# Loading the adapter's factors ahead of the dense weight, and the convolution's small parameters behind the first layer

### What is the reference?

```python
def cond(x, language_ids, W, Wr, A, B):
    base = einsum('btd,od->bto', x, W)                # dense, 512x512
    logits = einsum('btd,ed->bte', x, Wr) + bias      # 8 experts, top 2 kept
    gates = ...                                       # softmax of the top 2
    h = einsum('btd,erd->bter', x, A)                 # 8 experts x rank 16 = 128 rows
    return base + 2.0 * einsum('bter,bte,eor->bto', h, gates, B)

x = x + mamba2(cond(x, ...), in_proj_w, conv_w, conv_b, dt_bias, A_log, D, norm_weight, out_proj_w)
x = x + ffn(cond2(x, ...), rmsnorm_weight, Wg, Wu, Wd)   # int8 quantised products
```

### What does the change do?

On the SyncE queue `cat` and `cbt` are issued right after `xT`, ahead of the four quarters of `cwt`. On TensorE the low-rank product follows the logits, and the 14 keep-awake products follow it; the second factor's products open the four accumulation groups, and the dense products, all of them, close them. On ScalarE's queue `cw` and `cb` are issued after ScalarE's copies of `hT`, and `dcol` and `ncol` after the logarithm of the `dt` part.

```diff
             sy.dma_start(xT[:], x_t).then_inc(x_loaded, 16)
+            sy.dma_start(cat_[:], cond_at).then_inc(cat_loaded, 16)
+            sy.dma_start(cbt[:], cond_bt).then_inc(cbt_loaded, 16)
             for k in range(KT):
                 sy.dma_start(cwt[:, k, :], cond_wt[:, k, :]).then_inc(cwt_loaded[k], 16)
-                if k == 1:
-                    sy.dma_start(cat_[:], cond_at).then_inc(cat_loaded, 16)
-            sy.dma_start(cbt[:], cond_bt).then_inc(cbt_loaded, 16)
             sy.dma_start(wdt[:], in_wdt).then_inc(wdt_loaded, 16)
...
             act.dma_start(hrow[1:2, :], row_of(a_log)).then_inc(head_loaded, 16)
-            act.dma_start(cw[:], conv_w).then_inc(conv_loaded, 16)
-            act.dma_start(cb[:], conv_b).then_inc(conv_loaded, 16)
-            act.dma_start(dcol[:], d_col).then_inc(par_loaded, 16)
-            act.dma_start(ncol[:], norm_col).then_inc(par_loaded, 16)
             act.wait_ge(route, 4)
...
                 A(hT[:, o, :], psC[o][:, 0:SEQ], ACT.Copy).then_inc(h_kept[0], 1)
+            act.dma_start(cw[:], conv_w).then_inc(conv_loaded, 16)
+            act.dma_start(cb[:], conv_b).then_inc(conv_loaded, 16)
...
             A(lg[:], ex[:], ACT.Ln, bias=ones[:, 0:1]).then_inc(dt_act, 1)
+            act.dma_start(dcol[:], d_col).then_inc(par_loaded, 16)
+            act.dma_start(ncol[:], norm_col).then_inc(par_loaded, 16)
             act.wait_ge(conv_loaded, CONV_LOADS)
...
-            keep_awake(WARM_LOAD)
-            def dense(k, banks):
-                pe.wait_ge(cwt_loaded[k], 16)
-                for o in banks:
-                    M(psC[o][:, 0:SEQ], cwt[:, k, o * P:(o + 1) * P], xT[:, k, :], start=k == 0, stop=False)
-            dense(0, range(KT))
-            dense(1, range(KT))
             pe.wait_ge(cat_loaded, 16)
             for k in range(KT):
                 last = M(psS[1][:, 0:P], xT[:, k, :], cat_[:, k, :], start=k == 0, stop=k == KT - 1)
             last.then_inc(low_done, 1)
-            dense(2, range(KT))
-            dense(3, range(0, 2))
+            keep_awake(WARM_LOAD)
             pe.wait_ge(consts, 7)
             pe.wait_ge(gated_done, 1)
             turn(psT[:, 0:SEQ], gated[:].rearrange("p e r -> p (e r)"), ident[:]).then_inc(gated_turned, 1)
-            dense(3, range(2, KT))
...
             pe.wait_ge(cbt_loaded, 16)
             for o in range(KT):
-                M(psC[o][:, 0:SEQ], cbt[:, o * P:(o + 1) * P], Hg[:], start=False, stop=True).then_inc(h_done, 1)
+                M(psC[o][:, 0:SEQ], cbt[:, o * P:(o + 1) * P], Hg[:], start=True, stop=False)
+            for k in range(KT):
+                pe.wait_ge(cwt_loaded[k], 16)
+                for o in range(KT):
+                    last = M(psC[o][:, 0:SEQ], cwt[:, k, o * P:(o + 1) * P], xT[:, k, :], start=False, stop=k == KT - 1)
+                    if k == KT - 1:
+                        last.then_inc(h_done, 1)
```

### What did one profiled run look like?

One profiled execution on the slowest core, in us unless ns is written; L12 is line 12 of the kernel. 1 busy time (PEld: TensorE's weight loads), 2 busy tenths in 40 slices (PEclk: granted clock), 3 DMA queues, 4 the chain that ended last, 5 costly groups with the idle time before them and its releaser, 6 DMA issues.

```text
span 265.3 us, 5140 instructions; the slowest of 8 cores (262.8 to 265.3 us)
## 1 busy us (share of the span) xinstructions
PE 256.8 (97%) x1881; PEld 208.1 (78%) x1881; DVE 213.5 (80%) x536; ACT 148.9 (56%) x304; POOL 86.4 (33%) x137
## 2 busy tenths in 40 slices
PE   8699999999999999999999999999999999999995
PEld 6599999998878787969696969696978787646443
DVE  5125879979899789969995999599969997992684
ACT  0227556787373729585647663864567448773340
POOL 3006020004435061508451523344243521292240
PEclk9889999999999999999999999999999999999999
DMA  5999999999999999999999999999999986912001
GB/s 100 264 314 276 303 335 333 327 343 333 329 332 327 335 229 352 332 331 346 293 336 327 330 268 348 322 314 345 315 346 292 339 261 219 258 30 64 8 1 40
DMA packets 22794, 72.27 MB, mean 272 GB/s; under 512 B 11237, under 2 KB 11665, under 8 KB 16241
## 3 DMA queue, kind: packets, MB, share of 16 engines
q1 hardware_dynamic: 21897, 71.46, 86.9%
q10 hardware_dynamic: 728, 0.29, 0.4%
q0 software_dynamic: 144, 0.20, 0.3%
HBM read 69.33 MB, written 0.37 MB: 263 GB/s over the span
## 4 chain that ended last, share of the span: by engine, by line
PE 88%; DVE 4%; DMA 4%; ACT 1%; POOL 1%; issue 1%; SPq 0%; DVEq 0%; POOLq 0%
PE psG L1067 24%; PE psH L1067 22%; PE psO L1147 19%; PE psY L1119 6%; DMA cat<-cond_at 4%; PE psT L1110 3%; PE psH L1147 3%; PE psS L1096 3%; PE psH L1057 1%; DVE cv L771 1%; POOL gs L517 1%; PE psY L1233 1%; PE psS L1032 1%; PE psS L1233 1%; PE psH L1292 1%
## 5 line engine op out<-in xcount | busy, mean ns | idle before, releaser
L1067 PE MATMUL psG<-hT,wq 128*128 128x128 f32 x576 | 67.3, 275 | 0.1
L1067 PEld LDWEIGHTS psG<-hT,wq 128*128 128x128 f32 x576 | 65.9, 192 | 0.6 <-DVE cv L771 0.3
L1067 PEld LDWEIGHTS psH<-hT,wq 128*128 128x128 f32 x512 | 59.5, 192 | 2.0
L1067 PE MATMUL psH<-hT,wq 128*128 128x128 f32 x512 | 59.8, 275 | 0.0
L771 DVE SCALAR_TENSOR_TENSOR cv<-psH,cw,cv 128x127 f32<-128x127 f32 (+2 forms) x216 | 56.7, 336 | 0.9 <-ACT cv L530 0.9
L1147 PE MATMUL psO<-wo,xn 128*128 128x512 f32 x112 | 51.7, 604 | 0.0
L530 ACT ACTIVATE cv<-psH,cb,cw 128x128 f32<-128x128 f32 x72 | 27.0, 456 | 33.9 <-PE psH L1067 31.8
L401 POOL TENSOR_TENSOR sq<-sq 128x256 f32<-128x256 f32 x15 | 11.1, 741 | 106.0 <-ACT sq L566 106.0
L1147 PEld LDWEIGHTS psO<-wo,xn 128*128 128x128 f32 x112 | 20.1, 189 | 22.3 <-issue 22.3
L786 DVE TENSOR_TENSOR_SCAN LM<-psS,keep_gt 128x512 f32<-128x512 f32 x32 | 37.2, 1203 | 0.0
L560 ACT ACTIVATE xn<-xg,ncol 128x128 f32<-128x128 f32 x64 | 20.4, 388 | 15.5 <-DVE xg L811 15.5
(11 more groups left out here) (236 smaller groups left out, 297.3 us busy)
## 6 DMA issues: line engine op xcount, KB each, us to landing
wq<-in_w SPq DMA_DIRECT2D x34, 1024.0 KB, 20.4
wo<-out_w SPq DMA_DIRECT2D x16, 1024.0 KB, 21.4
raw<-w_gate_up SPq DMA_DIRECT2D x11, 512.0 KB, 20.5
raw<-w_down SPq DMA_DIRECT2D x4, 704.0 KB, 18.7
wq<-in_w SPq DMA_DIRECT2D x4, 512.0 KB, 13.9
gu_s<-ws_dram SPq DMA_DIRECT2D x1, 1408.0 KB, 7.5
cwt<-cond_wt SPq DMA_DIRECT2D x4, 256.0 KB, 9.2
c2wt<-cond_wt SPq DMA_DIRECT2D x1, 1024.0 KB, 6.4
```

Of the source, the lines that this page charges most:

```text
L1067: last = M(ps[:, t * P:(t + 1) * P], wq[i % W_SLOTS][:, k, t * P:(t + 1) * P], hT[:, k, :], start=k == 0, stop=k == KT - 1)
```

### What were the times without the change?

| | |
|---|---|
| time, median of 3 | 267.82 us |
| time of the profiled execution | 267.07 us |
| its span, slowest core (core 4); the others | 265.3 us; 262.8 to 264.8 us |
| TensorE busy | 256.8 us, 97% of the span |
| VectorE, ScalarE, GpSimd busy | 213.5, 148.9, 86.4 us |
| DMA | 72.27 MB, 272 GB/s mean |
| chain that ended last: TensorE's share | 88% |
| chain: `cat<-cond_at` load | 4% |

### What happened to the run time?

The edit cost 3.7% of the run time.

The changed kernel takes 1.0372 of the time of the kernel before (95% interval 1.0318 to 1.0426): 276.5, 276.69 and 279.1 us, against a median of 267.39 us for the kernel before on the same chip.

What follows compares the result with a forecast made beforehand. TensorE, gapless behind the first 18 us and 88% of the chain of waits, was taken as the bound. An earlier first projection against late convolution parameters gave 0.9 us gained to 1.5 lost, near zero: 267.9 us, range 266.3 to 269.6.

Steps and rivals of the forecast that it cites:

- the change is worth what moves the projections' start, less the hole behind it: Whole kernel: TensorE is gapless behind the first 18 us, so the gain is the projections' earlier start less any hole opened.
- the first projection would still be held by its weight and start 0.3 to 1.0 us sooner: First projection, core 3: starts when its weight lands, 18.01 us before; with ScalarE's small loads away, 0.3 to 1.0 us sooner.
- the first layer's output would be ready about 2 us sooner on core 4: Head, core 4: adapter rows no longer hold up the dense products, so `hT` is ready about two microseconds sooner.
- the 15.4 assumed: Issue of the convolution's parameters `cw` and `cb`, once `hT` is copied: at about 15.4 us.
- the late parameters land 7.2 to 9.7 us after their issue: Loads `cw` and `cb` ahead of the first convolution: 7.2 to 9.7 us to land, so between 22.6 and 25.1 us.
- the latest landing was put at 25.1 us: Late end of the landing range for `cw` and `cb`; the first convolution started at 22.35 us before.
- the forecast 5.3 us to the Gram products: From first convolution's start to its SiLU's end: 5.3 us, so Gram products can start at 27.9 to 30.4 us.
- A hole was forecast: Ahead of the Gram products: 1.4 us slack is eaten; mid-range, TensorE stands some tenths longer than it gained.
- the sum would lie between 0.9 us gained and 1.5 lost, near zero: Whole kernel: earlier projections against late convolution parameters, from 0.9 us gained to 1.5 lost, middle near zero: 267.9 us.

### Why was the prediction wrong?

The main cause of the measured loss is the bias of the convolution, 40 KB, which was issued behind the first layer, second in its queue behind the convolution's tap weights, and landed 11.5 to 13.7 us later. The Gram products, TensorE's first work on the convolution's output, had to wait for it: TensorE stood 3.5 to 7.4 us ahead of them, the hole, and then ran for some microseconds at half its clock. With the convolution's two parameter loads put back to the start, everything else of the change kept, the kernel took 1.0013 (0.9976 to 1.0049) of the time before. With the bias alone issued late, the hole was 0.6 to 2.4 us and the cores at full clock ended 1.85 us later in the median, so most of the loss needs both loads late, one behind the other.

- **That the change is worth what moves the projections' start, less the hole behind it**: right. On each of the eight cores the delay of the second Gram products is the growth of the span within 0.7 us (9.5 and 9.5 us on core 4, 4.6 and 4.5 on core 3).
- **That the first projection would still be held by its weight and start 0.3 to 1.0 us sooner**: right in kind for core 3, from which it was read, and too small: it started 1.5 us sooner there after a wait of 1.50 us. Over the eight cores it started between 1.7 us sooner and 0.7 us later, the later one on core 4, the slowest. The reason given, ScalarE's small loads out of the weight's way, is borne out in part: with these loads alone moved, the first projection started 0.35 to 2.25 us sooner on seven cores and 1.0 us later on the eighth; with the order at the head changed alone, between 1.8 us sooner and 1.2 us later, and the kernel took 266.9 and 267.59 us, as before.
- **That the first layer's output would be ready about 2 us sooner on core 4**: it came 0.7 us later in that trace (with the order at the head changed alone, 1.7 us sooner). The router's 16 KB landed 4.2 us after their issue instead of 3.0, TensorE stood 0.9 us before the logits, and the low-rank product and the keep-awake products, now ahead of everything, took 2.08 and 3.19 us where on core 3 they took 1.16 and 1.69. The granted clock is given as 1.00 there; the same products at nearly twice the time point to the array's lower rate. On the seven other cores the bias could be issued at 14.3 to 14.9 us, sooner than the 15.4 assumed.
- **That the late parameters land 7.2 to 9.7 us after their issue**: this step failed, and the sum with it. The first of them, the tap weights, took 9.4 to 10.4 us; the bias, second in its queue, 11.5 to 13.7. With the bias alone issued there it took 9.1 to 10.6. The durations had been read at the kernel's start, where the weight stream was just starting (tap weights and bias, on one core; on another the bias took 10.4 there), or for a load on another queue with nothing ahead of it, and the latest landing was put at 25.1 us; it was 26.3 to 32.2. From there the forecast 5.3 us to the Gram products hold: 26.39 + 5.4 = 31.8 us on core 3, 32.18 + 5.4 = 37.6 on core 4.
- **What was left out**: the clock behind the hole, 1.5 to 2.6 us by core. With the hole filled by idle products, core 4 took 4.02 us from the first Gram products to the second, as at full clock before, and not 5.61. A hole was forecast and no price was set on it beyond its length.
- **That the sum would lie between 0.9 us gained and 1.5 lost, near zero**: a head between 1.7 us gained and 0.7 lost met a hole and a clock that cost 5 to 9 us together, of which the hole is 3.5 to 7.4.

Why the small loads are so slow in that stretch is shown in part. With the loads one behind the other, core 4's four small loads landed at 27.7, 32.2, 35.7 and 40.7 us, 3.5 to 5.0 us apart, though the last three are 40, 32 and 32 KB; in the kernel before, at the start, the same four landed at 11.2, 12.8, 13.1 and 14.5 us. Each has 128 rows, and the profile counts 728 packets for five such loads and four tiny ones, about one a row. Between the landings of the tap weights and of the bias on core 4 (27.70 to 32.20 us) the queue of the big loads, q1, and that of ScalarE's loads, q10, moved (packets, MB, share of 16 engines):

```profile
q1 hardware_dynamic: 171, 1.26, 90.3%
q10 hardware_dynamic: 171, 0.05, 5.3%
```

So a small row waits its turn behind a big packet: one for one, and the same between these two landings on all eight cores (138 against 140 on core 0, 186 against 190 on core 7). The Trainium skill, "DMA: Bandwidth & Descriptors", Queues, rings and completion order, has each engine take turns between its queues by packets; these counts agree. On core 4 that is one pair for each of the 16 engines each 0.42 us, so the 8 rows an engine has of a load take some 3.4 us, an estimate from these rows. It fits that the bytes hardly count and the place in the queue does. The other part stays open: on every core of the changed kernel the first packet of ScalarE's queue moved only 3.5 to 6.2 us after the first small load was issued, while the big loads' packets went on. No run changed the size of the weight rows or the number of rows of the small loads.

### What carries over to other kernels?

A small load is not cheap when it is issued under a full weight stream: here it took 9 to 11 us for the first in its queue, whether 40 or 160 KB, and 2 to 6 more for each behind it, with turns taken row by row against the stream's packets. So issue parameters at the start, or 16 us ahead of their first use (the longest that the bias took in any of these runs was 15.9), the needed one first. Take a load's time to landing from the stretch that it moves into, and with the same loads ahead of it. Where work on other engines stands between two products and nothing else may run in between, by the program's order or for want of banks, a late input there opens a hole on TensorE, and to its length comes the clock behind it (here 1.5 to 2.6 us).

### What did the runs show of the hardware that was not expected?

- A load of 40 KB took 8.4 to 10.4 us at the start of the kernel, 9.1 to 10.6 us alone in the full stream, and 11.5 to 13.7 us there behind another of 128 rows (11.4 to 15.9 in the two runs that moved it so on the kernel before).
- While both queues had work, ScalarE's queue and the big loads' queue moved the same number of packets (171 and 171 in 4.5 us on core 4), though 0.05 MB on the one and 1.26 MB on the other.
- Fourteen equal keep-awake products took 1.69 us on seven cores and 3.19 on the eighth, core 4, in one execution, at a granted clock of 1.00 in its rows; in the first microseconds they took 3.17 us on all eight, with 1.00 there too. The durations of known products can tell the rate where the clock's column doesn't. Core 3, then core 4:

```profile
6.83 1.69 PE L1009 MATMUL psO<-warm 128*128 128x256 bf16 x14
```

```profile
9.91 3.19 PE L1009 MATMUL psO<-warm 128*128 128x256 bf16 x14
```
